# Layer 0 of a four-layer recurrent model: ACT makes the scan's decay and share tiles one loop iteration earlier

## The chip, the core and the metric

The kernel runs on one core of a Trainium2 chip. The core's engines work side by side and meet only at semaphores: TensorE (PE, matmuls into PSUM; PEld is its loading of weights), VectorE (DVE), ScalarE (ACT, functions from tables that are loaded set by set), GpSimd (POOL) and SyncE (SP, which here issues DMAs). Each engine takes its own instructions in the order in which they are written. The metric is the device time of one execution in microseconds (us).

## What is computed

Four layers are run over 2 x 1024 tokens of width 128. The change touches one stage of layer 0, in which two independent pieces of the layer share the core. The first is a selective scan with 16 states:

```python
dA = jnp.einsum('bld,dn->bldn', delta, A)
dB_u = jnp.einsum('bld,bld,bln->bldn', delta, u, B)
dA_cumsum = jnp.exp(jnp.flip(jnp.cumsum(jnp.flip(dA_shift, axis=1), axis=1), axis=1))
xs = jnp.cumsum(dB_u * dA_cumsum, axis=1) / (dA_cumsum + 1e-12)
y = jnp.einsum('bldn,bln->bld', xs, C)
```

The second is a mixture of 8 experts, of which each token takes its best two:

```python
h = jax.nn.gelu(jnp.einsum('bnd,dh->bnh', x, W1) + b1, approximate=False)
h = jax.nn.gelu(jnp.einsum('bnh,hk->bnk', h, W2) + b2, approximate=False)
return jnp.einsum('bnh,hd->bnd', h, W3) + b3
```

## The kernel before

The kernel is a row of stages, and no stage starts before the last has ended on every engine. The stage of the change is `experts_and_scan`. Its experts are worked off in 23 blocks (`n_blocks`) of 256 token rows, and its scan in 32 steps (`n_steps`, one for each of 16 states and 2 sequences). One loop of 25 iterations, i = 0 to 24, is written out on every engine.

**The experts.** In iteration i TensorE runs `first(i)` (four groups of matmuls, block i), `second(i-1, m)` for m = 0 to 3 (four groups, 512 x 512 weights, block i-1) and `third(i-2)` (the result of block i-2). Between m = 1 and m = 2 `turn_rows(i+1)` transposes the rows of the next block. The eight groups of `first` and `second` go round three PSUM banks (`HIDDEN = 3`), so a group waits until ACT has taken the group three before it with a Gelu (line 863). DVE takes the transposed rows from PSUM in `take_rows` (line 917), and `third` waits for that copy. DVE takes the results in `take_result` (line 924); POOL scatters them (line 951), and SP fetches weights and rows for later blocks.

**The scan.** For step k TensorE spreads one row of B and one of C over the partitions (`spread_step`, line 837); the spread of C waits until step k-1 has used the last one. DVE then runs four instructions: w = du * B (line 902), the scan itself (line 907, which needs `decay[k % 3]`), the product with `share[k % 3]` (line 910) and the product with C (line 913, which frees the C banks). POOL adds the outcome to y (line 945). ACT makes `decay` (Exp, line 874) and `share` (Tanh, line 876). These functions lie in another table set than Gelu, so `decays` begins with a table load (line 872) and the Gelu after it with another (line 863). Both tiles have three buffers: the decay of step k waits for the semaphore `shared` of step k-3.

**The order.** The table that gives the steps to the iterations is `3 * k // 2 == 2 * i + half`. It repeats every three iterations, and the text names them by i mod 3:

- kind 1 (i = 1, 4, 7, ...): one step, in the second half of the iteration. Its spread stands behind `second` and ahead of `third`.
- kind 2 (i = 2, 5, 8, ...): one step, in the first half. Its spread stands ahead of `first`.
- kind 0 (i = 0, 3, 6, ...): a step in each half.

DVE follows the same order: steps of the first half, `take_rows(i+1)`, steps of the second half, `take_result(i-2)`. ACT runs the four Gelus of `first(i)`, two of `second(i-1)`, then `decays` for all steps of iteration i, then the last two Gelus. Iteration 0 alone has its decays in front.

Of the kernel before, what the change touches and what calls it, by code (L numbers as in the profile page):

```python
# [708 lines left out]
def experts_and_scan(kit, arrivals, dram, slots_dram, results_dram, block_experts, xn, h1, h2, delta, stacked, du, suffix, y,  # L709
# [25 lines left out]
    def scan_steps(i, half):  # L735
        return [k for k in range(n_steps) if 3 * k // 2 == 2 * i + half]

    with Stage(kit, "e0") as st:
# [7 lines left out]
        @block.sync  # L746
        def _(sp):
            def fetch(n, b):
                e = sp.value_load(block_experts[:, b:b + 1], min_val=0, max_val=N_EXP0 - 1)
                piece = dram[bass.ds(e, 1), :, starts[n]:starts[n] + PIECES0[n]].rearrange("a p n -> p (a n)")  # L750
                sp.dma_start(ring[n][b % 2], piece).then_inc(landed[n][b % 2], 16)

            def fetch_rows(b):
                if b >= X_RING:
                    sp.wait_ge(arrivals.returned[(b - X_RING) % 2], 32 * ((b - X_RING) // 2 + 1))
                sp.dma_start(rows_in[b % X_RING], slots_dram[b * ROWS0:(b + 1) * ROWS0].rearrange("(h p) n -> p h n", p=P)
                             ).then_inc(rows_landed[b % X_RING], 16)

            for b in range(2):
                fetch(0, b)  # L760
            sp.wait_ge(arrivals.scattered, 16 * TOP0 * NT)
            for b in range(2):
                fetch_rows(b)
            for b in range(2):
                fetch(1, b)
            for b in range(2):
                fetch(2, b)
            for i in range(n_blocks):
                if i + 2 < n_blocks:
                    sp.wait_ge(gelu_done, max(8 * i, 4))  # L770
                    fetch(0, i + 2)
                    fetch_rows(i + 2)
                if 1 <= i and i + 1 < n_blocks:
                    sp.wait_ge(gelu_done, 8 * i + 4)
                    fetch(1, i + 1)
                if 2 <= i:
                    sp.wait_ge(taken, i - 1)
                    fetch(2, i)
            for r in range(2):
                sp.wait_ge(arrivals.returned[r], 32 * ((n_blocks - 1 - r) // 2 + 1))  # L780
# [75 lines left out]
        @block.scalar  # L856
        def _(act):
            group = [0]

            def gelu(out, bias):  # L860
                g = group[0]
                act.wait_ge(hidden, g + 1)
                nc.scalar.activation(out, kit.bank(g % HIDDEN)[:, 0:ROWS0], ACT.Gelu, bias=bias).then_inc(gelu_done, 1)  # L863
                group[0] = g + 1

            def decays(steps):

                for k in steps:
                    if k >= 3:
                        act.wait_ge(shared, k - 2)  # L870
                    if k == steps[0]:
                        nc.scalar.preload_act_table_set("exp_and_others")
                    of = slice(k % 2 * SEQ, (k % 2 + 1) * SEQ)
                    nc.scalar.activation(decay[k % 3], kit.slot(delta)[:, of], ACT.Exp,
                                         scale=a_neg[:, k // 2:k // 2 + 1]).then_inc(decay_ready, 1)
                    nc.scalar.activation(share[k % 3], kit.slot(suffix)[:, of], ACT.Tanh, bias=kit.c("half_log_eps"),
                                         scale=a_half[:, k // 2:k // 2 + 1]).then_inc(share_ready, 1)

            for i in range(n_blocks + 2):
                steps = scan_steps(i, 0) + scan_steps(i, 1)  # L880
                if i == 0:
                    decays(steps)
                if i < n_blocks:
                    w = ring[0][i % 2]
                    for m in range(HB):
                        gelu(first_hidden[i % 2][:, m], w[:, HID + m:HID + m + 1])
                for m in range(HB):
                    if 1 <= i <= n_blocks:
                        w = ring[1][(i - 1) % 2]
                        gelu(second_hidden[(i - 1) % 2][:, m], w[:, HB * HID + m:HB * HID + m + 1])  # L890
                    if m == 1 and i > 0 and steps:
                        decays(steps)

        @block.vector
# [1284 lines left out]
```

## Time and profile before

| what | us |
|---|---|
| three runs: lowest, median, highest | 2646.35, 2651.59, 2654.5 |
| the profiled execution, its own time | 2645.92 |
| its span, first to last instruction | 2643.9 |
| PE busy / DVE busy / ACT busy / POOL busy in the span | 2168.4 / 1635.4 / 1081.1 / 288.8 |
| mean granted clock of TensorE, of full speed | 0.864 |

The span holds all four layers, so the shares of it say little on one stage. Some 2 us of the execution lie outside the span. In the rows further down, times count from the start of the span, an entry in square brackets is idle time of that engine just before the row, and the arrow names what ended it.

### The profile page before, as it was taken

How to read it: one execution, taken by the hardware profiler on the slowest of the kernel's cores; microseconds unless marked ns; L12 is line 12 of the kernel's file. 1: busy time of each engine (PE TensorE's matmuls, PEld its weight loads, DVE VectorE, ACT ScalarE, POOL GpSimd, SP SyncE). 2: the span in 40 equal slices, each digit the busy share in tenths (PEclk: the TensorE clock that was granted, in tenths of full speed). 3: DMA queues.
4: the chain of work that ended last, by engine and by line, in shares of the span. 5: the costliest groups of instructions: out<-in, count | busy, mean ns of one | idle time of the engine just before them, and what ended most of it. 6: DMA issues, size and time to landing. Idle time of an engine off the chain costs nothing. (4 is left out here: it accounts for less than half of the span.)

```text
span 2643.9 us, 30512 instructions
## 1 busy us (share of the span) xinstructions
PE 2168.4 (82%) x11396; PEld 1030.3 (39%) x11396; DVE 1635.4 (62%) x2357; ACT 1081.1 (41%) x1310; POOL 288.8 (11%) x395
## 2 busy tenths in 40 slices
PE   6287787757999997799797977576699999958997
PEld 3166666531333331344473432364123333233443
DVE  3544544438888883555465556976688888643333
ACT  2454554430666666222132221002246666813333
POOL 1422222320000000000000000600200000000000
PEclk7688888885999998799797987756689999967999
DMA  4333333113222211000000000000222222010000
GB/s 139 97 100 109 96 114 114 58 33 35 25 29 34 29 21 31 28 0 0 27 1 1 0 0 0 0 2 1 24 27 28 32 32 29 9 52 8 9 0 16
DMA packets 50611, 92.14 MB, mean 35 GB/s; under 512 B 18224, under 2 KB 28208, under 8 KB 46736
## 3 DMA queue, kind: packets, MB, share of 16 engines
q1 hardware_dynamic: 43648, 81.51, 14.4%
q0 software_dynamic: 2496, 5.13, 0.5%
q10 hardware_dynamic: 4320, 3.55, 0.4%
q8 instruction: 91, 1.49, 0.2%
q14 instruction: 56, 0.46, 0.1%
HBM read 60.52 MB, written 9.21 MB: 26 GB/s over the span
## 5 line engine op out<-in xcount | busy, mean ns | idle before, releaser
L1212 DVE TENSOR_REDUCE scratch<-psum 128x1 f32<-128x512 f32 x1024 | 683.1, 691 | 93.8 <-PE psum L1151 83.5
L1275 ACT ACTIVATE slots<-psum 128x1024 f32<-128x1024 f32 x512 | 524.2, 1024 | 338.8 <-PE psum L1163 334.0
L1151 PE MATMUL psum<-slots 96*128 96x512 bf16 x1024 | 426.4, 418 | 45.4 <-DMA slots<-experts 30.3
L1130 PE MATMUL psum<-slots 128*32 128x256 f32 x4096 | 325.9, 391 | 1.8 <-ACT slots L1275 1.7
L1163 PE MATMUL psum<-slots 99*128 99x512 bf16 x1024 | 309.1, 383 | 0.0
L1151 PEld LDWEIGHTS psum<-slots 96*128 96x128 bf16 x1024 | 99.1, 97 | 353.5 <-DVE scratch L1212 237.5
L791 PE MATMUL psum<-slots,experts 128*128 128x256 f32 x920 | 218.8, 395 | 0.0
L791 PEld LDWEIGHTS psum<-slots,experts 128*128 128x128 f32 x920 | 180.3, 201 | 31.9 <-issue 5.0
L1130 PEld LDWEIGHTS psum<-slots 128*32 128x32 f32 x4096 | 81.2, 108 | 218.8 <-issue 201.1
L1888 DVE TENSOR_TENSOR slots<-slots 128x2048 f32<-128x2048 f32 x32 | 73.4, 2292 | 150.1 <-ACT slots L1880 150.1
L863 ACT ACTIVATE slots<-psum,experts 128x256 f32<-128x256 f32 x184 | 82.5, 473 | 199.4 <-PE psum L791 199.0
L907 DVE TENSOR_TENSOR_SCAN slots<-slots 128x1024 f32<-128x1024 f32 x32 | 79.8, 2492 | 124.3 <-issue 68.7
L1336 DVE TENSOR_TENSOR slots<-slots,psum 128x512 f32<-128x512 f32 x100 | 68.7, 687 | 123.4 <-ACT slots L1328 123.4
L1880 ACT ACTIVATE slots<-psum,small_sb 128x512 f32<-128x512 f32 x128 | 88.0, 687 | 136.1 <-PE psum L1862 136.1
L1328 ACT ACTIVATE slots<-psum 128x512 f32<-128x512 f32 x100 | 59.7, 597 | 196.8 <-PE psum L1311 196.8
L1163 PEld LDWEIGHTS psum<-slots 99*128 99x128 bf16 x1024 | 95.8, 99 | 83.3 <-issue 32.0
L1862 PE MATMUL psum<-slots,experts 128*128 128x512 f32 x256 | 116.9, 601 | 2.6 <-PEq L116 2.6
L291 PE MATMUL psum<-slots,small_sb 128*128 128x512 f32 x112 | 62.6, 719 | 68.0 <-PEq L116 68.0
L1869 PE MATMUL psum<-slots,experts 128*128 128x512 f32 x256 | 115.3, 594 | 0.0
L1310 PE MATMUL psum<-slots,experts 128*128 128x512 f32 x200 | 105.6, 610 | 5.3 <-PEq L116 5.3
L945 POOL TENSOR_TENSOR slots<-slots 128x1024 f32<-128x1024 f32 x32 | 75.3, 2352 | 280.5 <-DVE slots L913 280.5
L1311 PE MATMUL psum<-slots,experts 128*128 128x512 f32 x200 | 103.9, 601 | 0.0
(287 smaller groups left out, 2605.2 us busy)
## 6 DMA issues: line engine op xcount, KB each, us to landing
experts<-experts_in SPq DMA_DIRECT2D x23, 1026.0 KB, 5.1
slots<-experts SPq DMA_DIRECT2D x384, 48.0 KB
experts<-experts_in SPq DMA_DIRECT2D x23, 320.0 KB, 2.9
experts<-experts_in SPq DMA_DIRECT2D x23, 258.0 KB, 2.8
slots<-scratch SPq DMA_DIRECT2D x256, 1.5 KB
slots<-slots SPq DMA_DIRECT2D x128, 32.0 KB
experts<-experts_in SPq DMA_DIRECT2D x8, 512.0 KB, 4.7
experts<-experts_in SPq DMA_DIRECT2D x1, 3072.0 KB, 10.0
```

Of the source, the lines that this page charges most:

```text
L791: last = nc.tensor.matmul(kit.bank(g % HIDDEN)[:, 0:ROWS0], lhs, rhs, start=n == 0, stop=n == len(operands) - 1)
L863: nc.scalar.activation(out, kit.bank(g % HIDDEN)[:, 0:ROWS0], ACT.Gelu, bias=bias).then_inc(gelu_done, 1)
L1130: last = nc.tensor.matmul(kit.bank(6 + c)[32 * j:32 * j + 32, at:at + CH // 2], v[:, KT * b + t, h // 2 * 2:h // 2 * 2 + 2, :], probs[:, ( ...
L1151: nc.tensor.matmul(kit.bank(c), qs[0:PAIR_ROWS, r, t * P:(t + 1) * P], ks[0:PAIR_ROWS, r, c * CH:(c + 1) * CH], start=True, stop=True).the ...
L1163: last = nc.tensor.matmul(banks_b[u % 2][:, c * CH:(c + 1) * CH], ks[0:FULL_ROWS, r, t * P:(t + 1) * P], qs[0:FULL_ROWS, r, c * CH:(c + 1) ...
L1212: nc.vector.tensor_reduce(half_max[:, i % 2, t, c:c + 1], kit.bank(c), AX.X, ALU.max, negate=True).then_inc(maxed, 1)
L1275: nc.scalar.activation(probs[:, u % RING, :], banks_b[u % 2], ACT.Exp, scale=scale).then_inc(exped, 1)
L1310: nc.tensor.matmul(kit.bank(2 * (i % 2)), weight(gate(m)), kit.chunk(xn, c), start=True, stop=True)
L1311: nc.tensor.matmul(kit.bank(2 * (i % 2) + 1), weight(up(m)), kit.chunk(xn, c), start=True, stop=True).then_inc(product, 1)
L1862: nc.tensor.matmul(kit.bank(m), w1(e, m), kit.chunk(xn, c), start=True, stop=True).then_inc(hidden, 1)
L1869: last = nc.tensor.matmul(kit.bank(4 + c), w2(e, k), kit.chunk(hidden_slots[(i - 1) % 2], k), start=False, stop=e == n_exp - 1 and k == HB ...
L1880: nc.scalar.activation(kit.chunk(hidden_slots[i % 2], m), kit.bank(m), ACT.Relu, bias=kit.w("f_b1")[:, HB * e + m:HB * e + m + 1]).then_in ...
```

## The change

ACT's call of `decays` in iteration i makes the tiles for the steps of iteration i+1 in place of those of iteration i. Iteration 0 makes its own in front, as before, and those of iteration 1 behind the four Gelus of `first(0)`. Nothing else is edited; on the other engines the instructions and their order stay the same.

```diff
             for i in range(n_blocks + 2):
-                steps = scan_steps(i, 0) + scan_steps(i, 1)
+                steps = scan_steps(i + 1, 0) + scan_steps(i + 1, 1)
                 if i == 0:
-                    decays(steps)
+                    decays(scan_steps(0, 0) + scan_steps(0, 1))
...
-                    if m == 1 and i > 0 and steps:
+                    if m == 1 and steps:
                         decays(steps)
```

On ACT, at the start of the stage, the order before had ten Gelus (four of `first(0)`, four of `first(1)`, two of `second(0)`) between the first decays and those of step 2:

```order
L863 ACT_TABLE_LOAD
L863 ACTIVATE slots<-psum,experts 128x256 [waits e0_hidden] x10
L872 ACT_TABLE_LOAD
L874 ACTIVATE slots<-slots,scratch 128x1024
L876 ACTIVATE slots<-slots,consts_sb,scratch 128x1024
L863 ACT_TABLE_LOAD
L863 ACTIVATE slots<-psum,experts 128x256 [waits e0_hidden] x8
```

The order of the change has them behind the four Gelus of `first(0)`, and the next decays (step 3) six Gelus later:

```order
L863 ACT_TABLE_LOAD
L863 ACTIVATE slots<-psum,experts 128x256 [waits e0_hidden] x4
L872 ACT_TABLE_LOAD
L874 ACTIVATE slots<-slots,scratch 128x1024
L876 ACTIVATE slots<-slots,consts_sb,scratch 128x1024
L863 ACT_TABLE_LOAD
L863 ACTIVATE slots<-psum,experts 128x256 [waits e0_hidden] x6
```

From there on every group of decays stands one iteration (eight Gelus) earlier than it did. The two steps of a kind 0 iteration are now made in kind 2, the step of kind 1 in kind 0, and the step of kind 2 in kind 1.

At the end of the stage ACT's order before had the last decays (step 31, used in iteration 23) two Gelus ahead of the end:

```order
L863 ACTIVATE slots<-psum,experts 128x256 [waits e0_hidden] x4
L872 ACT_TABLE_LOAD [waits e0_shared]
L874 ACTIVATE slots<-slots,scratch 128x1024
L876 ACTIVATE slots<-slots,consts_sb,scratch 128x1024
L863 ACT_TABLE_LOAD
L863 ACTIVATE slots<-psum,experts 128x256 [waits e0_hidden] x2
```

In the order of the change they stand six Gelus ahead of it:

```order
L863 ACTIVATE slots<-psum,experts 128x256 [waits e0_hidden] x8
L872 ACT_TABLE_LOAD [waits e0_shared]
L874 ACTIVATE slots<-slots,scratch 128x1024
L876 ACTIVATE slots<-slots,consts_sb,scratch 128x1024
L863 ACT_TABLE_LOAD
L863 ACTIVATE slots<-psum,experts 128x256 [waits e0_hidden] x6
```

The last iteration with matmuls of `second` (i = 23) thus has no decays between its Gelus any more.

## Rows read from the trace of the kernel before

**Rows 1.** Waits of the stage: engine line <- releaser: us, times, longest.

```profile
DVE slots L907 <- issue: 68.7, 8, 9.8
PE psum L837 <- DVE slots L913: 57.5, 16, 4.2
DVE slots L907 <- ACT slots L874: 55.0, 7, 8.2
PE psum L827 <- DVE slots L917: 33.4, 7, 4.8
```

**Rows 2.** The seven kind 2 and kind 0 pairs: us, then busy us.

```profile
sum 262.25, PE 202.16 PEld 167.36 DVE 113.70 ACT 133.44 POOL 71.43; mean PE 28.88 PEld 23.91 DVE 16.24 ACT 19.06 POOL 10.20
```

**Rows 3.** Timeline, iteration 7 (kind 1): start, duration, engine, line, [idle before].

```profile
225.07 5.39 PE L791 MATMUL psum<-slots,experts 128*128 128x256 f32 x24
...
230.99 1.28 ACT L872 ACT_TABLE_LOAD   x1
...
233.97 1.03 PE L837 MATMUL psum<-slots,sel_sb 96*128 96x512 bf16 x4
...
234.84 1.95 PE L827 MATMUL psum<-experts,slots 128*128 128x128 f32 x16
...
235.88 0.84 ACT L863 ACTIVATE slots<-psum,experts 128x256 f32<-128x256 f32 x2
...
240.72 0.60 PE L837 MATMUL psum<-slots,sel_sb 96*128 96x512 bf16 x2 [3.50 <-DVE slots L913]
```

**Rows 4.** Timeline, iteration 8 (kind 2).

```profile
240.92 1.21 DVE L902 TENSOR_TENSOR slots<-slots,psum 128x1024 f32<-128x1024 f32 x1
241.16 7.03 PE L791 MATMUL psum<-slots,experts 128*128 128x256 f32 x24
...
248.72 1.28 ACT L872 ACT_TABLE_LOAD   x1
250.02 1.15 ACT L874 ACTIVATE slots<-slots,scratch 128x1024 f32<-128x1024 f32 x1
...
251.25 2.29 DVE L907 TENSOR_TENSOR_SCAN slots<-slots 128x1024 f32<-128x1024 f32 x1 [9.13 <-issue]
...
255.98 0.42 DVE L917 COPY slots<-psum 128x256 f32<-128x256 f32 x1
...
256.65 3.75 PE L827 MATMUL psum<-experts,slots 128*128 128x128 f32 x16 [4.78 <-DVE slots L917]
```

**Rows 5.** Timeline, iteration 9 (kind 0).

```profile
261.90 5.74 PE L791 MATMUL psum<-slots,experts 128*128 128x256 f32 x24
...
268.17 1.28 ACT L872 ACT_TABLE_LOAD   x1
...
270.70 2.29 DVE L907 TENSOR_TENSOR_SCAN slots<-slots 128x1024 f32<-128x1024 f32 x1 [8.19 <-ACT slots L874]
...
275.24 0.84 ACT L863 ACTIVATE slots<-psum,experts 128x256 f32<-128x256 f32 x2
...
275.57 0.60 PE L837 MATMUL psum<-slots,sel_sb 96*128 96x512 bf16 x2 [3.81 <-DVE slots L913]
...
276.10 3.58 PE L827 MATMUL psum<-experts,slots 128*128 128x128 f32 x16
```

**Rows 6.** Timeline, matmuls behind two other stalls: iterations 1 and 11.

```profile
116.46 5.39 PE L791 MATMUL psum<-slots,experts 128*128 128x256 f32 x24
...
295.67 5.38 PE L791 MATMUL psum<-slots,experts 128*128 128x256 f32 x24
```

**Rows 7.** Timeline, Gelus of iterations 0 and 1, and the stage's end.

```profile
112.46 1.41 ACT L863 ACTIVATE slots<-psum,experts 128x256 f32<-128x256 f32 x3 [0.38 <-PE psum L791]
...
117.10 1.77 ACT L863 ACTIVATE slots<-psum,experts 128x256 f32<-128x256 f32 x4 [3.23 <-PE psum L791]
...
521.35 3.12 PE L827 MATMUL psum<-experts,slots 128*128 128x128 f32 x16 [3.11 <-DVE scratch L924]
...
527.29 0.96 POOL L951 DMA_INDIRECT results<-scratch,slots  x1 [0.30 <-issue]
```

## The prediction, made before the changed kernel ran

> **What bounds the kernel now.** I read first the list of waits over this stage, then the timeline of one whole round of three iterations, then the table of busy time by iteration. The list of waits is to show who waits for whom. DVE's scan instruction sat idle 15 times, together 55.0 + 68.7 us; seven of these waits are put down to ACT's Exp, eight only to "issue" [rows 1]. I take them all for the same wait. In iteration 8 the scan that is marked "issue" starts at 251.25, and the Exp ended at 250.02 + 1.15 = 251.17. And from the start of ACT's table load to the scan are 2.53 us there (248.72 to 251.25), as they are in iteration 9 (268.17 to 270.70), where the same wait is marked with ACT. So in kinds 2 and 0 the first scan step stands some 8 to 9 us on DVE until ACT makes its decay in the middle of the same iteration [rows 4, 5].
>
> The timeline is to show what hangs on it. TensorE runs without a pause for most of an iteration and then meets DVE. In kind 2 `third` waits 4.78 us for `take_rows` (L917), which is queued on DVE behind the late step [rows 4]. In kind 0 the second spread of C waits 3.81 us until the late first step has used its C (L913) [rows 5]. In kind 1 the decay is in time, as its step comes in the second half; there the next spread of C still waits 3.50 us, since it follows the last one too closely: from the spread at 233.97 DVE needs until 240.7 for its four instructions [rows 3]. Over the stage these are seven waits for L917 with 33.4 us, and sixteen for L913 with 57.5 us, of which the kind 0 ones and the kind 1 ones are about a half each [rows 1]. TensorE with its waits is therefore the path of this stage; ACT, DVE and POOL are busy 19.06, 16.24 and 10.20 us of the 262.25 / 7 = 37.5 us that a kind 2 and kind 0 pair takes [rows 2].
>
> **What a TensorE iteration costs without stalls.** Iteration 7 shows it. From its start at 225.07 to the spread at 233.97 are 8.90 us (`first`, transposes, `second`), the spread takes 0.87 until `third` begins at 234.84, and `third` takes 1.95 [rows 3]. The sum is 11.72 us. After a stall the same work is dearer. `third` takes 3.75 us behind the 4.78 us stall and 3.58 us behind the 3.81 us stall, against 1.95 us where TensorE came without a pause [rows 3 to 5]. The first 24 matmul passes of kind 2, behind the 3.50 us stall, took 7.03 us in iteration 8 and 5.38 us in iteration 11 [rows 4, 6]. The timeline has the long form in five of the seven kind 2 iterations (2, 5, 8, 14, 17) and the short one in two.
>
> **The change part by part.** No instruction is added, removed or changed in size; ACT's decay groups stand eight Gelus earlier. Four places follow.
>
> (a) Kind 2. The decay of its step is ready before the step begins. L902 starts at 240.92 and takes 1.21, so the scan could start at 242.1 and not at 251.25; `take_rows`, 4.73 us behind the scan's start in the row, would then be due near 246.9 and waits for the transposes alone, at about 248.4. TensorE ends `second` near 251.9, so its stall of 4.78 us is gone [rows 4]. The iteration then has 8.90 + 1.95 + the 0.87 of the next spread = 11.72 us, and 1.65 us (7.03 - 5.38) more where its start is slow, as I take it to be in five of seven [rows 4, 6].
>
> (b) Kind 0. Its first step ends some 6.2 us after its spread (1.2 + 2.3 + 1.2 + 1.2 and the gaps), and the second spread comes 8.90 us after the iteration's start, so the 3.81 us stall goes too; again 11.72 us [rows 3, 5].
>
> (c) ACT's block as a new wait. While ACT loads the table, makes decay and share, and loads Gelu's table again, the Gelu of `second`'s m = 2 stands behind it, and with three banks the second group of the next `first` needs that Gelu. A block with one step takes 235.88 - 230.99 = 4.89 us, and m = 2's Gelu ends near 11.3 after the iteration's start. TensorE needs it at 11.72 + 0.44 = 12.16: no wait in kinds 1 and 0 [rows 3]. A block with two steps, which now lies in kind 2, takes 275.24 - 268.17 = 7.07 us, and the Gelu ends 13.8 us after the start [rows 5]. In the short form TensorE waits 13.8 - 12.16 = 1.6 us. In the long form ACT's block starts 7.56 us after the iteration's start (241.16 to 248.72) in place of 6.27, so the Gelu ends at 15.1 and TensorE needs it at 13.81: 1.3 us [rows 4, 5]. Behind a stall of 2.00 us in iteration 1 the next 24 passes took 5.39 us, so I charge no slow matmuls for this one [rows 6]. Bounds: nothing, if the Gelus slip past; 3 us, if the matmuls behind it are slow as behind the longer stalls.
>
> (d) ACT's waits for `shared`. The step three earlier has always run in the iteration before, or earlier; the closest case is the second step of a kind 0 iteration, made from about 7 us into kind 2, whose buffer is that of the kind 1 step, which DVE finishes as kind 2 begins (its L913 releases the spread at 240.72) [rows 3, 4]. No wait; were there one, the last two Gelus and with them TensorE would stand behind it. SP's fetches hang on the same Gelu and result counts and come earlier with them; TensorE has no DMA wait in the round shown, and I charge none.
>
> The sum of pairs: long form 2 x 11.72 + 1.65 + 1.3 = 26.4 us, short form 2 x 11.72 + 1.6 = 25.0 us. Five and two of them are 182.0 us against 262.25 us before [rows 2], a gain of 80 us. Kind 1 keeps its 3.50 us stall and its length. At the start, step 2's block now stands ahead of `first(1)`'s Gelus: the last Gelu of `first(0)` ended at 112.46 + 1.41 = 113.87, so the next can begin at 113.87 + 4.89 = 118.8 and not at 117.10; its fourth group waits for that, and I charge 1.5 us [rows 3, 7]. At the end, the last `third` waits 3.11 us, from 518.24 to 521.35, until DVE has ended step 31 and taken the result before. Without that it waits for the taking alone, some 0.6 us, and behind the shorter stall I take 1.95 in place of 3.12 us for it: it ends 3.7 us earlier, and so does POOL's last issue behind it [rows 3, 7]. In all 80 - 1.5 + 3.7 = 82.2 us.
>
> The Trainium skill, page "ScalarE: Activation LUTs", section "What ACT_TABLE_LOAD costs", speaks against part (c): it gives each switch of table set a drain of about 1.38 us beside the load. In iteration 8 the load lasts 1.28 us and the Exp starts 1.30 us after the load began, and the block of 4.89 us is the two loads and the two functions with nothing between [rows 3, 4]. By the page, with two drains in each block, the sum would be an estimate of some 34 us less gain; the row has no room for them, and I go by the row.
>
> **Rivals.**
>
> *The waits go, the slow matmuls stay.* If the matmuls stay as slow as they are behind the stalls, although the stalls are gone, only idle time is gained: 33.4 + 7 x 3.81 = 60 us, less seven waits of part (c), 10 us, less 1.5 at the start and with 3.7 at the end: 52 us, or 2594 us [rows 1, 5]. For it speaks that the 3.50 us stall stays; against it, that `third` in kind 1 ran in 1.95 us one iteration after a slow one [rows 3].
>
> *ACT's block is dearer.* If each of the two table loads kept ACT for another stretch of its own length, 1.28 us, the Gelu of m = 2 would end at 13.9 in kind 0, 1.7 us late, and kind 2's wait would grow by 2.6: 4.3 us in each of seven rounds, 30 us: 2594 us. Against it stands the row with no gap [rows 3, 4]. The drain of the Trainium skill's page "ScalarE: Activation LUTs" would be such a stretch.
>
> *Slower: ACT's block has no cover.* Before, TensorE stood still at DVE anyway while ACT switched tables. If after the change it waited out each block in full (4.89 + 4.89 + 7.07 = 16.85 us in three iterations), more would be lost than the pair gains without part (c), 37.46 - 24.6 = 12.9 us: 4 us in each of seven rounds, 2674 us. It decides from 12.9 us of waiting in three iterations on; the cover of 3.6 us of `second`, 1.95 of `third` and 0.87 of spread in the rows allows no more than about 2 [rows 3].
>
> *No change.* Were the eight "issue" waits not for the decay, or another wait of equal length stood behind it on DVE, the time would stay at 2646 us. The equal end times in rows 4 speak against it.
>
> **How the numbers follow.** The profiled execution took 2645.92 us; less 82.2 it is 2564. Its time lies 5.7 us under the median of the three runs, so a median after the change may be some 2569; I put the time at 2565. Chances: forecast 0.75, with a range of its own of 2550 to 2582 (all seven starts short, or 2 us more wait in each round); slow matmuls stay 0.13; dearer block 0.02; still faster than the range 0.02; no change 0.03; slower 0.05. The range that holds eight in ten reaches from 2547 to the second case at 2597. A measurement of this kernel tells some 0.3% from no change, so faster 0.92, same 0.03, slower 0.05.
>
> **What the profile of the changed kernel would show.** DVE's scan has no wait for L874 or "issue" of 7 us or more; TensorE has no wait of `third` for L917; of the sixteen waits for L913 those of 3.50 us remain and those of 3.81 go; `third` takes about 1.95 us in all kinds; a new wait of L791 for ACT's Gelu appears, 1 to 2 us, once in three iterations; a pair of kinds 2 and 0 takes 25 to 26.5 us in place of 35.7 to 38.3. The prediction is wrong if that new wait is over 4 us, if the granted clock in kinds 2 and 0 stays at its 0.8 to 0.9, or if a DMA wait of weights appears.

## The result and the profile after

The changed kernel takes 2575.11 us (median of four runs, 2571.75 to 2576.09) against 2650.58 us before (2646.35 to 2654.5). The ratio is 0.9713, with a 95% interval of 0.9695 to 0.9731: 75 us or 2.9% less. The forecast was 2565 us with a range of 2547 to 2597. The profiled execution took 2576.09 us with a span of 2574.1 us, 69.8 us less than the span before.

The list of waits over the stage after the change, where the columns are those of [rows 1]:

```profile
PE psum L837 <- DVE slots L913: 30.5, 9, 4.2
...
PE psum L791 <- ACT slots L863: 9.8, 8, 1.4
...
PE psum L827 <- DVE scratch L924: 0.6, 1, 0.6
```

Of the rows of [rows 1], three are gone: DVE's scan has no wait for ACT's Exp and none for "issue", and `third` has none for L917. Of the sixteen waits for L913 nine are left. One wait is new: TensorE's `first` group waits for a Gelu, 9.8 us in all. The seven pairs of a kind 2 and a kind 0 iteration, to be set beside [rows 2] (us, then busy us of each engine):

```profile
sum 183.17, PE 173.65 PEld 145.96 DVE 107.57 ACT 132.29 POOL 92.93; mean PE 24.81 PEld 20.85 DVE 15.37 ACT 18.90 POOL 13.28
```

They fell from 262.25 to 183.17 us, 79.1 us, with nearly the same busy time on ACT. TensorE's own busy time fell too, from 202.16 to 173.65 us, for the same instructions. So 28.5 of the 79.1 us are faster matmuls, and the other 50.6 us are idle time.

The granted clock of TensorE shows where the faster matmuls come from. In the rows below, the window and its length come first, then the busy us of PE, PEld, DVE, ACT and POOL (with the number of instructions); behind them come the granted clock as a share of 2.4 GHz, the busy share of the DMAs and their GB/s. Before, the first row is the `third` of iteration 8 and the second the pair of iterations 8 and 9:

```profile
256.65:260.20 3.55, 3.55 (x17) 3.49 (x18) 0.00 (x0) 0.00 (x0) 1.84 (x1) 0.50 0.90 268
241.16:279.48 38.32, 29.72 (x126) 24.53 (x124) 16.35 (x13) 19.06 (x26) 10.54 (x7) 0.82 0.31 88
```

After, the same two:

```profile
233.53:235.32 1.79, 1.79 (x18) 1.77 (x17) 0.00 (x0) 1.79 (x3) 0.00 (x0) 1.00 0.00 0
222.44:249.35 26.91, 25.55 (x126) 21.38 (x124) 15.33 (x13) 18.93 (x26) 13.76 (x7) 0.92 0.33 104
```

Behind the 4.78 us stall `third` ran at the lower of the clock's two levels (0.50, or 1.2 GHz); without the stall it runs at the upper one (1.00, or 2.4 GHz). Over the seven pairs the clock was 0.82 to 0.86 before and is 0.90 to 1.00 after. In kind 0 it is 1.00 (0.89 to 0.90 before); in kind 2 it is 0.81 to 1.00 (0.75 to 0.82 before), since the first passes are still slow in six of its seven iterations. The timeline of one round after the change, from kind 1 (iteration 7, from 205.98) over kind 2 (from 222.44) into kind 0 (from 236.18), stands beside [rows 3 to 5]:

```profile
214.87 1.03 PE L837 MATMUL psum<-slots,sel_sb 96*128 96x512 bf16 x4
...
221.62 1.03 PE L837 MATMUL psum<-slots,sel_sb 96*128 96x512 bf16 x2 [3.50 <-DVE slots L913]
...
222.44 7.58 PE L791 MATMUL psum<-slots,experts 128*128 128x256 f32 x24
223.06 3.09 DVE L907 TENSOR_TENSOR_SCAN slots<-slots 128x1024 f32<-128x1024 f32 x1
...
230.28 0.43 DVE L917 COPY slots<-psum 128x256 f32<-128x256 f32 x1 [1.62 <-PE psum L801]
...
230.55 1.28 ACT L872 ACT_TABLE_LOAD   x1
...
233.53 1.95 PE L827 MATMUL psum<-experts,slots 128*128 128x128 f32 x16
...
236.18 0.60 PE L791 MATMUL psum<-slots,experts 128*128 128x256 f32 x2
...
237.61 2.60 ACT L863 ACTIVATE slots<-psum,experts 128x256 f32<-128x256 f32 x6
238.14 5.05 PE L791 MATMUL psum<-slots,experts 128*128 128x256 f32 x22 [1.36 <-ACT slots L863]
...
247.56 1.95 PE L827 MATMUL psum<-experts,slots 128*128 128x128 f32 x16
```

The scan of kind 2 starts 0.62 us after the iteration, not 10.1 us. `take_rows` (L917) now waits for the transposes alone. `third` runs in 1.95 us in kinds 2 and 0, where it took 3.75 and 3.58. The 3.50 us stall at the end of kind 1 stays, and the first 24 passes behind it stay slow: in the seven kind 2 iterations they take 5.38 to 8.00 us, 47.9 us in all, against 5.38 to 7.03 us and 45.9 us before. Then, 1.96 us into kind 0, comes the wait that part (c) of the prediction spoke of: ACT's block with two steps, from 230.55, ends as the Gelus start at 237.61, and TensorE waits 1.36 us for the first of them.

For the runs below I use one stretch of the trace, from the first expert matmul of iteration 0 to the end of the last `third`. It took 414.0 us before (110.51 to 524.47) and 335.9 us after (111.87 to 447.79): 78.1 us less.

### The profile page after: what moved, and what is told of

It reads as the page before. It is cut to its first block and busy times, and to the rows that moved or that the text cites. A ratio compares the mean times of both kernels' runs of the same rounds, so it can differ in the third digit from the quotient of the medians.

```text
span 2574.1 us, 30512 instructions
## 1 busy us (share of the span) xinstructions
PE 2155.0 (84%) x11396; PEld 1015.2 (39%) x11396; DVE 1639.1 (64%) x2357; ACT 1080.1 (42%) x1310; POOL 313.2 (12%) x395
## 5 line engine op out<-in xcount | busy, mean ns | idle before, releaser
L1862 PE MATMUL psum<-slots,experts 128*128 128x512 f32 x256 | 116.9, 601 | 2.6 <-PEq L116 2.6
L1869 PE MATMUL psum<-slots,experts 128*128 128x512 f32 x256 | 115.3, 594 | 0.0
L1310 PE MATMUL psum<-slots,experts 128*128 128x512 f32 x200 | 105.4, 610 | 5.3 <-PEq L116 5.3
L1311 PE MATMUL psum<-slots,experts 128*128 128x512 f32 x200 | 104.2, 603 | 0.0
L1188 POOL CAST scratch<-scratch 128x8 bf16<-128x8 f32 x64 | 12.1, 189 | 746.2 <-DVE scratch L1216 746.2
L1319 PE MATMUL psum<-slots,experts 128*128 128x512 f32 x200 | 101.8, 593 | 0.4 <-DVE slots L1340 0.4
```

Of the source, the lines that this page charges most:

```text
L1310: nc.tensor.matmul(kit.bank(2 * (i % 2)), weight(gate(m)), kit.chunk(xn, c), start=True, stop=True)
L1311: nc.tensor.matmul(kit.bank(2 * (i % 2) + 1), weight(up(m)), kit.chunk(xn, c), start=True, stop=True).then_inc(product, 1)
L1319: nc.tensor.matmul(kit.bank(4 + c), weight(down(m)), kit.chunk(acts, (i - 2) % 4), start=m == 0, stop=m == blocks - 1)
L1862: nc.tensor.matmul(kit.bank(m), w1(e, m), kit.chunk(xn, c), start=True, stop=True).then_inc(hidden, 1)
L1869: last = nc.tensor.matmul(kit.bank(4 + c), w2(e, k), kit.chunk(hidden_slots[(i - 1) % 2], k), start=False, stop=e == n_exp - 1 and k == HB ...
```

## The experiments

All but the last four have four timings each; ratios are to the kernel before, with their 95% interval, and where two changed kernels are compared, medians are. The last four have one execution each. A stretch is always that of one profiled execution.

**One part of the change at a time.** First the step of kind 2 alone is made ahead (the number of the iteration picks what ACT makes):

```diff
-                steps = scan_steps(i + 1, 0) + scan_steps(i + 1, 1)
+                steps = (scan_steps(i, 0) + scan_steps(i, 1) if i % 3 != 2 and i > 0 else []) + (scan_steps(i + 1, 0) if i % 3 == 1 else [])
```

> Of the change only one part: the step of kind 2 alone has its decay and share made one iteration ahead (in kind 1, together with kind 1's own step); the steps of kinds 1 and 0 are made in their own iteration, as before. The stretch from the first expert matmul of iteration 0 to the end of the last third took 414.0 us before and 335.9 us with the whole change. Theory (a late decay costs its stall and the slow matmuls behind it): kind 2 falls from 20.7 to some 13.4 us, kind 0 stays at 17 to 17.6, and no double block lies in kind 2: 414 - 51 - 3 at the end = 360 us, total near 2596 us. Rival (only idle time is gained): 414 - 33 - 3 = 378 us, total near 2614 us.

Measured: 2603.76 us, ratio 0.9829 (0.9808 to 0.9851), the stretch 360.6 us. The waits for L917 are gone, those for L913 are all sixteen there, 57.5 us.

Then the first step of kind 0 alone:

```diff
-                steps = scan_steps(i + 1, 0) + scan_steps(i + 1, 1)
+                steps = ((scan_steps(i, 1) if i % 3 == 0 else scan_steps(i, 0) + scan_steps(i, 1)) if i > 0 else []) + (scan_steps(i + 1, 0) if i % 3 == 2 else [])
```

> The other part alone: only the first step of each kind 0 iteration is made one iteration ahead (in kind 2, behind kind 2's own step); all others in their own iteration, as before. Theory: the 3.81 us stall of kind 0 goes and the third behind it takes 1.95 in place of 3.1 to 3.6 us; kind 2 keeps its 4.78 us stall, under which the double block of ACT is hidden. 414 - 7 x 5.5 = 376 us for the stretch, total near 2612 us. Rival (idle time alone): 414 - 27 = 387 us, total near 2623 us. If the two parts add up, the gains of this run and of the one with kind 2 alone come to about 92 us, of which the whole change keeps 78, since only in it the double block is on the path (10 us) and the start is later (2 us).

Measured: 2608.57 us, ratio 0.9842 (0.9824 to 0.986), the stretch 374.4 us. Both stretches come out at the theory's figures (360 and 376 us) and 12 to 18 us under those of idle time alone. The gains, 53.4 and 39.6 us, add up to 93.0 us, and the whole change has 78.1. Of the 15 us between, 11.5 are the new wait: kind 0 takes 13.17 us with the whole change and 11.53 us in this run, where no Gelu is waited for, so each wait of 1.36 us costs 1.64. Another 2 us are the later start. The rest is small differences in matmul speed that no run here assigns to a place.

**What ACT's block costs.** One more table load ahead of the block, in kind 2 or in kind 1:

```diff
+                    if k == steps[0] and k >= 3 and k % 4 == 0:
+                        nc.scalar.preload_act_table_set("natural_log_exp_and_others")
                     if k == steps[0]:
                         nc.scalar.preload_act_table_set("exp_and_others")
```

This is the one for kind 2; `k % 4 == 3` picks kind 1.

> The changed kernel with one more table load (1.28 us) ahead of the decays in each of the 7 kind 2 iterations that make two steps. Theory (TensorE waits out the end of that block, 1.36 us each time): each load is paid in full, the wait grows to 2.6 us, the stretch to 335.9 + 9 = 345 us. Rival (the block is still covered, the 1.36 us have another cause): no change.

Measured: 2595.45 us, ratio 0.9785 (0.9763 to 0.9807), the stretch 358.3 us. That is more than twice the dose of 9 us. The timeline of this kernel shows why, in the second and third of the seven waits:

```profile
198.76 6.70 PE L791 MATMUL psum<-slots,experts 128*128 128x256 f32 x22 [2.65 <-ACT slots L863]
...
245.39 5.05 PE L791 MATMUL psum<-slots,experts 128*128 128x256 f32 x22 [2.65 <-ACT slots L863]
```

Each wait grew from 1.36 to 2.65 us, so the load is paid in full, 9 us. But behind it the 22 passes took 6.70 to 6.73 us in six of the seven rounds (granted clock 0.74 in the row of 198.76, 1.00 in that of 245.39), where all seven had 5.05 us behind the wait of 1.36 us: 10 us more. The last 3.4 us are the first passes of kind 2, 51.3 us in all against 47.9. The block is on the path, and a longer one costs more than its length.

> The changed kernel with one more table load (1.28 us) ahead of the decays in each of the 8 kind 1 iterations that make one step. Theory: covered by the rest of the iteration and the 3.50 us stall at its end, the stretch stays at 336 us within 1 us. Rival (every lengthening of ACT's blocks costs): 336 + 10 = 346 us.

Measured: 2573.63 us, ratio 0.9713 (0.9695 to 0.973), the stretch 332.6 us. The same load costs nothing in kind 1, where the stall at the end of the iteration covers it. The stretch is even 3 us shorter than expected, because two of the seven kind 2 starts were short here and one was in the profile of after.

**Idle TensorE against slow TensorE.** The kernel before, with matmuls of constants in two stalls, so that TensorE works while it waits (only what nothing reads is added):

```diff
+            def fill(n):
+                g = group[0]
+                pe.wait_ge(gelu_done, g - HIDDEN + 1)
+                for _ in range(n):
+                    nc.tensor.matmul(kit.bank(g % HIDDEN)[:, 0:ROWS0], kit.c("ident"), kit.consts[:, 0:ROWS0], start=True, stop=True)
...
                 for k in scan_steps(i, 1):
-                    spread_step(k)
+                    spread_step(k, 8 if i % 3 == 0 and i > 0 else 0)
+                if i % 3 == 2 and i < n_blocks:
+                    fill(10)
```

> The kernel before, with matmuls of constants that nothing reads, issued into a hidden bank that is free: 10 in the 4.78 us stall of kind 2 ahead of third, 8 in the 3.81 us stall of kind 0 ahead of the second spread of C. The decays stay late and DVE is as late as before; only TensorE no longer stands still. Theory (the matmuls behind a stall are slow because TensorE stood still): third takes 1.95 us in kinds 2 and 0, the spreads behind it run at full speed, 7 x 4.4 = 31 us are gained with no wait of the chain removed: the stretch 383 us, total near 2620 us. Rival (the slow matmuls belong to the place, for instance to what DVE, POOL or the DMAs do then): 414 us, or some us more.

Measured: 2633.2 us, ratio 0.9925 (0.9903 to 0.9946), the stretch 395.6 us. TensorE does more work, waits for the same late DVE, and the kernel is 20 us faster. Its timeline in kind 2 (iteration 8; L800 is the filling, L833 is `third`):

```profile
233.12 7.90 PE L791 MATMUL psum<-slots,experts 128*128 128x256 f32 x24
...
244.53 4.48 PE L800 MATMUL psum<-consts_sb 128*128 128x256 f32 x20
249.48 2.02 PE L833 MATMUL psum<-experts,slots 128*128 128x128 f32 x16 [0.47 <-DVE slots L927]
```

`third` takes 2.02 us in place of 3.75 at the same place with the same neighbours, and its granted clock (249.48 to 251.34) is 1.00 in place of 0.50, so its slowness came from standing still and not from the place. The gain fell 13 us short of the expectation. Some 7 of these lie in the first passes of kind 2, behind the stall that was not filled: they took 7.86 to 7.90 us in five of seven rounds, longer than the 7.03 us of [rows 4]. Why they were longer here is not shown.

**Better than the change.** Two edits take away what it left. The decays stand behind the first Gelu of `second`:

```diff
-                    if m == 1 and steps:
+                    if m == 0 and steps:
                         decays(steps)
```

> The changed kernel with the decays behind the first Gelu of second (m = 0) in place of the second one. ACT's block starts some 1.8 us earlier, the Gelu that stands behind it is now that of m = 1, which TensorE needs 0.44 us earlier than that of m = 2. Theory: the wait of 1.36 us in each of 7 rounds shrinks to 0.2 or less, the stretch falls from 335.9 to some 328 us, total near 2567 us. Rival (the waits only change their place): 336 us.

Measured: 2562.92 us, ratio 0.9669 (0.9647 to 0.969), the stretch 326.2 us; the wait is 0.16 us in each of the seven rounds, as in the first of them:

```profile
150.46 5.45 PE L791 MATMUL psum<-slots,experts 128*128 128x256 f32 x24 [0.16 <-ACT slots L863]
```

And the spread of C in kind 2 comes later, with DVE's `take_rows` between two instructions of that step:

```diff
                 for k in scan_steps(i, 0):
-                    spread_step(k)
+                    spread_step(k, (0,) if i % 3 == 2 else (0, 1))
...
+                    if m == 1 and i % 3 == 2:
+                        for k in scan_steps(i, 0):
+                            spread_step(k, (1,))
...
                 nc.vector.tensor_tensor(w, kit.slot(du)[:, at:at + SEQ], b_banks, ALU.mult).then_inc(b_used, 1)
+                if between is not None and between < n_blocks:
+                    take_rows(between)
```

> The changed kernel without the 3.50 us stall that is left at the end of kind 1: in kind 2 the spread of C is issued behind m = 1 of second and the transposes, in place of right behind the spread of B, and DVE takes the next rows between L902 and L907 of that step, so that they don't queue behind it. Theory: kind 1 ends at 12.0 in place of 16.1 to 16.5 us and kind 2 starts at full speed, some 5.5 us in each of 7.3 rounds: the stretch 296 us, total near 2535 us. Rival (DVE is late in kind 2 then, and TensorE waits for the rows or for the C banks instead): half of it, 316 us.

Measured: 2526.61 us, ratio 0.9524 (0.9504 to 0.9544), the stretch 288.4 us. That is 8 us better than expected. Most of it is an eighth stall, the 4.23 us ahead of iteration 2, which went with the seven of 3.50 us; the part up to that iteration became 5.7 us shorter.

> Both: the late spread of C in kind 2 and the decays behind m = 0. Theory: gains add, the stretch 288 us, total near 2527 us. Rival: with the 3.50 us stall gone ACT's blocks have less cover, and the Gelus or DVE hold TensorE again: 296 us or more.

Measured: 2519.17 us, ratio 0.9503 (0.9479 to 0.9528), the stretch 279.9 us. This version beats both kernels. Its busy time over the stage (columns as in the rows of the granted clock above):

```profile
110.00:400.00 290.00, 276.06 (x1462) 231.54 (x1462) 209.98 (x174) 207.02 (x291) 146.08 (x78) 0.99 0.47 149
```

TensorE no longer waits for DVE or ACT within a round, its granted clock is 0.99 over the stage, and its 276 us of work fill most of the stretch.

**The rest of the program.** The two profiles of before and after differ by 78.1 us in the stretch, but by 69.8 us in the span. The first expert matmul came 1.4 us later, and the gap behind the last `third` was 0.7 us shorter. The other 7.6 us lie where nothing was changed: from the first matmul of `combine` to the end of the span are 2107.9 us before and 2115.5 us after. Both kernels were profiled once more, and the changed one twice with a small copy by DVE ahead of layer 1:

```diff
+    pause(kit, "pause", 128)
     layer_norm(kit, "n1", X, XN, 3, 4)
```

> The changed kernel once more, for a second profile. From the first matmul of combine to the end of the span, where no instruction was changed, the profile of before has 2107.9 us and that of the change 2115.5 us; the profiles so far fall into two groups, 2108 to 2111 (L653 at a median of 594 to 598 ns) and 2115 to 2118 (632 to 634 ns). Theory (TensorE's clock in the spread stages falls one way or the other by chance, whatever the kernel): this kernel can show either group again, independent of the change. Rival (an earlier end of the first stage always puts it into the slow group): 2115 to 2118 us again.

> The kernel before once more, for a second profile. Theory (chance): the rest of the program takes 2108 to 2111 or 2115 to 2118 us, either may come. Rival (fixed by the kernel): 2108 us again with L653 at 596 ns.

Measured: the changed kernel 2571.37 us, and 2111.5 us for the rest; the kernel before 2650.31 us, and 2111.3 us. The same two kernels thus differ from their own first profiles by 4.0 and 3.4 us in the rest, and their stretches hardly (335.1 and 413.6 us).

> The changed kernel with one more small stage ahead of layer 1, a copy of 128 columns by DVE that nothing reads; it moves all later stages by 1 to 3 us against the start of the program. Theory (the two groups hang on when the spread stages come, not on what is in the first stage): the group may change, to 2108 to 2111 us plus the pause. Rival: 2115 to 2118 us plus the pause.

> The same with a copy of 2048 columns, some 1 to 2 us longer. Theory and rival as for the short pause; if the moment alone decides, one of the two pauses should show the other group than the change without a pause.

Measured: 2567.76 and 2574.8 us; the rest, pause included, 2108.3 and 2115.4 us. So the changed kernel, with a pause, can have the short rest as well as the long one. The two groups are not as clear as I had put them: the second profiles have times between the two, nearer to the short one, but a median of 634 ns at L653 as in the long one. What the long rest loses is TensorE's clock in stages that spread rows over the partitions (L653). Two stretches with such a stage hold 7.1 of the 7.6 us. One is the 37 or 42 us ahead of layer 1's experts, first in the profile of before, then in that of after (columns as above):

```profile
1060.00:1097.40 37.40, 19.46 (x84) 11.81 (x82) 19.69 (x73) 8.84 (x6) 1.38 (x1) 0.73 0.05 22
```

```profile
983.20:1024.90 41.70, 25.93 (x84) 12.92 (x83) 19.70 (x73) 8.86 (x7) 1.38 (x1) 0.54 0.05 20
```

The same 84 matmuls ran 6.5 us longer in the second. The other stretch took 135.4 us before (from 1397.0, granted clock 0.89) and 138.2 us after (from 1324.0, 0.85). That the moment at which these stages come decides it fits the pauses, but one profile of each kernel can't tell it from chance, and that stays open.

## Why the prediction was right, point by point

**The bound.** All fifteen waits of the scan were for the decay, those marked "issue" too: none is left. The rival *no change* falls with them.

**Parts (a) and (b), the stalls and the slow matmuls behind them.** Right in the mechanism. In size, 80 us were forecast for the pairs and 79.1 measured, but so close a match is partly luck, since three small errors nearly cancel. An iteration without stalls takes 11.53 us (307.61 to 319.14 after the change) and not 11.72: the sum counted the whole 1.95 us of `third`, though in [rows 3] the next group starts 1.78 us after it. That is 2.7 us too much in fourteen iterations. The slow starts of kind 2 cost 10.2 us in place of 8.3, with six of seven slow and not five. The new wait cost 11.5 us in place of 9.7. The two parts run alone gave the stretches expected of them within 2 us, and filling the stalls showed that the slow matmuls belong to standing still. Against the rival *the waits go, the slow matmuls stay* stands the 1.95 us of `third` after the change, at the upper level of the clock.

**Part (c), ACT's block as a new wait.** Right: 1.36 us in each of seven rounds against 1.3 to 1.6 forecast, with no slow matmuls behind it (5.05 us for 22 passes, granted clock 1.00). It lies nearer to a cliff than I had said: 1.28 us more of the block cost 20 us by the medians. The rivals *ACT's block is dearer* and *no cover* fall with the size of the wait, and with the load in kind 1 that cost nothing.

**Part (d), `shared` and the DMAs.** No wait for either appeared in the loop.

**Kind 1.** Here the text was short. I had left its length as it was; seven of them took 2.2 us more in all. From the start of iteration 2 to that of iteration 23 were 374.8 us before (132.94 to 507.70) and 297.8 after (136.25 to 434.08); without the pairs that leaves 112.5 and 114.7 us. The spread of C behind the 3.50 us stall took 1.03 us in six of seven, where the row of before has 0.60.

**Start and end.** The start cost 2.0 us (1.5 forecast), the end gave 3.1 us (3.7 forecast).

**The time.** The terms together are 79.1 - 2.2 - 2.0 + 3.1 = 78.0 us, against 82.2. That is the stage. The forecast of 2565 us lies 10 us under the median, and the larger part of this is the term that the sum lacked, the rest of the program. I took it as fixed, and over the profiles of this study without a pause it was between 2107.9 and 2117.7 us. The profile of before that I worked from happened to have the shortest rest. The text of the prediction saw that this execution lay 5.7 us under the median and came to some 2569 us, but then went down to 2565; the 2569 would have been nearer.

**The signs.** The granted clock did not stay: the pairs went from 0.82 to 0.86 up to 0.90 to 1.00. The new wait kept under 4 us and no DMA wait of weights appeared. A pair takes 24.70 to 27.33 us; 25 to 26.5 were forecast.

## What to carry to other kernels

A producer that is late for one consumer can hold a third engine through a queue: here ACT made DVE late, and TensorE waited for a small copy that stood behind the late step. When the wait is on TensorE, count the matmuls behind it as well as the wait: of the 79 us gained in the pairs 28.5 were faster matmuls, and keeping TensorE busy with useless work was worth 20 us by itself. And once a stall is gone, look at what it covered; moving ACT's block by one Gelu was worth another 12 us, and spreading C later 49 us.

## What was not expected of the hardware

A wait of 1.36 us left the matmuls behind it at 5.05 us for 22 passes in seven of seven rounds; one of 2.65 us made it 6.70 to 6.73 us in six of seven. Both come at the same place of the round.

POOL's indirect DMA issues take longer where they now run beside DVE's scan. In the profile of after, all fourteen that start during a scan took 2.75 to 2.79 us; the other 32, and all 46 before, where none starts during a scan, took 0.95 to 1.00. In kind 2 it has:

```profile
224.15 2.79 POOL L951 DMA_INDIRECT results<-scratch,slots  x1 [0.15 <-POOL slots L945]
```

It begins while the scan of 223.06 to 226.15 is running; no engine on the path waited for it here. The scan too is longer beside work on POOL: this one took 3.09 us while POOL's addition (L945, 221.65 to 224.00) was running, and 2.29 us is its time alone, before as well as after.
